# The determinant recurrence of an eigensolver's leaf sweeps moved from VectorE to ScalarE, with the ticks per sweep and the last graphs' products rearranged

**Profiler page.** The page is one execution under the profiler, slowest core; times in us unless marked ns, Lnnn a source line. Parts: engine busy times, 40 slices in busy tenths (PEclk is TensorE's granted clock), DMA queues, the critical chain, the costliest instruction groups (busy, mean ns, idle before and its releaser), DMA issues.

```text
span 3441.5 us, 51520 instructions
## 1 busy us (share of the span) xinstructions
PE 3026.2 (88%) x12398; PEld 2040.6 (59%) x12398; DVE 2804.8 (81%) x10477; ACT 1434.5 (42%) x4403; POOL 761.3 (22%) x2145
## 2 busy tenths in 40 slices
PE   5777966666644499999999999999999999999998
PEld 4666853333333366666666666666666666666665
DVE  6888679999999788877778778887778787888776
ACT  4777631111124144444444444444444444444443
POOL 1211113333333022221122221222112222222221
PEclk9999667776755699999999999999999999999999
DMA  3223210000001044444444444444444444444444
GB/s 102 84 85 85 73 40 1 1 1 1 1 15 43 30 136 151 150 155 151 152 151 150 155 152 151 153 150 153 153 151 152 150 152 154 151 153 152 147 151 139
DMA packets 408990, 385.71 MB, mean 112 GB/s; under 512 B 34367, under 2 KB 329347, under 8 KB 408691
## 3 DMA queue, kind: packets, MB, share of 16 engines
q1 hardware_dynamic: 408691, 382.41, 35.9%
HBM read 208.74 MB, written 173.54 MB: 111 GB/s over the span
## 4 chain that ended last, share of the span: by engine, by line
PE 70%; DVE 22%; ACT 4%; issue 3%; DMA 0%; SPq 0%; DVEq 0%; ACTq 0%; POOL 0%; POOLq 0%
PE ps_f L610 14%; PE ps_e L566 6%; PE ps_c L587 6%; PE ps_u L603 6%; PE ps_a L577 6%; PE ps_u L604 6%; PE ps_u L584 6%; PE ps_h L572 3%; PE ps_w L597 3%; PE ps_h L592 3%; PE ps_a L557 2%; PE ps_f L393 2%; DVE sb_hist L1273 1%; DVE sb_w_b L1264 1%; PE ps_f L400 1%
## 5 line engine op out<-in xcount | busy, mean ns | idle before, releaser
L1521 DVE STREAM_TRANSPOSE sb_turned_p<-sb_prob 128x512 f32<-128x512 f32 x512 | 549.1, 1113 | 47.7 <-POOL sb_prob L928 19.6
L610 PEld LDWEIGHTS ps_f<-sb_key,sb_x 121*128 121x128 f32 x2048 | 516.5, 323 | 93.9 <-issue 62.3
L772 ACT ACTIVATE sb_prob<-ps_f,sb_nmax 128x256 f32<-128x256 f32 x1024 | 474.7, 471 | 132.1 <-DVE sb_nmax L1553 132.1
L610 PE MATMUL ps_f<-sb_key,sb_x 121*128 121x256 f32 x2048 | 515.7, 395 | 0.4 <-ACT sb_key L801 0.3
L928 POOL TENSOR_TENSOR sb_prob<-sb_prob,sb_rinv 128x512 f32<-128x512 f32 x256 | 267.6, 1045 | 847.2 <-DVE sb_rinv L1531 847.2
L1553 DVE TENSOR_REDUCE sb_nmax<-ps_f 128x4 f32<-128x1024 f32 x256 | 313.4, 1224 | 75.7 <-PE ps_f L610 62.5
L1516 DVE TENSOR_REDUCE sb_phi<-ps_a 128x256 f32<-128x512 f32 x256 | 177.0, 692 | 155.2 <-PE ps_a L577 140.4
L781 ACT ACTIVATE sb_h<-ps_h,sb_b 128x120 f32<-128x120 f32 x256 | 92.5, 361 | 503.3 <-PE ps_h L562 459.2
L584 PE MATMUL ps_u<-sb_x,sb_UTI 120*120 120x512 f32 x512 | 263.2, 595 | 5.5 <-DVE sb_xs L1548 5.5
L1535 DVE TENSOR_TENSOR sb_x<-ps_c,sb_b 120x512 f32<-120x512 f32 x256 | 177.1, 692 | 109.0 <-PE ps_c L587 98.1
L566 PE MATMUL ps_e<-sb_x,sb_gT 121*128 121x512 f32 x512 | 264.5, 599 | 0.4 <-DVE sb_x L1535 0.4
(11 more groups left out here) (476 smaller groups left out, 5990.6 us busy)
## 6 DMA issues: line engine op xcount, KB each, us to landing
prob_dram<-sb_turned_p SPq DMA_DIRECT2D x256, 512.0 KB, 3.0
sb_probT<-prob_dram SPq DMA_DIRECT2D x1024, 128.0 KB, 3.0
sb_xs<-in_x_dram SPq DMA_DIRECT2D x256, 240.0 KB, 3.3
out_dram<-sb_xs SPq DMA_DIRECT2D x128, 240.0 KB, 3.4
hw_dram<-sb_hwo SPq DMA_DIRECT2D x128, 60.0 KB, 1.6
sb_hw<-hw_dram SPq DMA_DIRECT2D x128, 60.0 KB, 2.6
sb_W<-in_L_gnn_W_dram SPq DMA_DIRECT2D x4, 256.0 KB
sb_b<-in_L_gnn_b_dram SPq DMA_DIRECT2D x2, 240.0 KB
```

Of the source, the lines that this page charges most:

```text
L610: last = mm(b_f[:, c * NPOOL:(c + 1) * NPOOL], x2[0:N + 1, Y % XB, c::ROWCH], key[:, Y % 2, :], start=True, stop=True)
L772: e = A(prob[:, Z % 2, c, :], b_f[:, c * NPOOL:(c + 1) * NPOOL], ACT.Exp, bias=nmax[:, Z % 2, c:c + 1], accum_out=rsum[:, Z % 2, c:c + 1])
L1521: V.transpose(turned_p[:, Z % 2, 4 * half:4 * half + 4, :].rearrange("p f (x c) -> p f c x", c=ROWCH), prob[:, Z % 2, :, half * 128:(half ...
```

**Starting point.**

| what | value |
|---|---|
| median of 3 runs | 3442.31 us |
| the profiled execution: time, span | 3443.29 us, 3441.5 us |
| busy over the whole span: PE, DVE, ACT, POOL | 3026.2, 2804.8, 1434.5, 761.3 us |
| from 700 to 800 us (rounds and sweeps): DVE | 93.88 us, 859 instructions |
| the same 100 us: PE, ACT, POOL | 71.07, 14.38, 34.51 us |
| the same 100 us: granted TensorE clock | 0.73 of full |
| from 1000 to 1050 us (pivots and sweeps): DVE, ACT, PE | 47.38, 21.61, 21.04 us |

**Computes.**

```python
Ln = dinv[:, None] * (jnp.diag(degv) - A) * dinv[None, :]
_, U = jnp.linalg.eigh(Ln)                       # 120 x 120
# per layer, h = relu(layernorm(x)):
agg = jnp.einsum('vn,bvd->bnd', U, features)     # features = h
h = jax.nn.relu(agg @ W1 + b1)
x = h @ W2 + b2
g_x, theta_x, phi_x = ...                        # 1x1 convolutions, two of them max-pooled
f_div_C = softmax(theta_x @ phi_x)
y = f_div_C @ g_x
z = batchnorm(wo @ y) + x
out = jnp.einsum('nv,bvd->bnd', U, z) + z        # added to the layer's input
```

**Change tried.** The recurrence `det[i] = D[i] * det[i+1] - E[i+1] * det[i+2]`, which VectorE ran in 29 ticks of a sweep, two per entry, becomes 15 steps on ScalarE: one activation `Identity` with the determinant as per-partition scale and the earlier product as per-partition bias, and one `Copy` with a per-partition scale for the next product. Each step waits for both activations of the step before. VectorE has 19 ticks without a sweep instruction of its own there, except the turning of the vectors, and then waits for ScalarE. A sweep has 44 ticks instead of 53, so that a round's 176 counting steps fill the ticks of four sweeps exactly. The last 17 graphs' products move to the rounds' sweeps, one graph in each of the first three sweeps of a round.

```diff
-        QS = 53
+        QS, BEFORE_DET, AFTER_DET = 44, 18, 7
...
         def beside_sweeps(k):
 
-            first = BESIDE + 3 * (k - ROUNDS * SWEEPS_ROUND)
-            return [g for g in range(first, first + 3) if BESIDE <= g < GRAPHS]
-
-        def beside_sweep(k, g):
-
-            for place, graph in enumerate(beside_sweeps(k)):
-                if 0 <= g - (15 + 12 * place) < 13:
-                    yield graph, g - (15 + 12 * place)
+            first = BESIDE + k - k // SWEEPS_ROUND
+            return [first] if k % SWEEPS_ROUND < SWEEPS_ROUND - 1 and first < GRAPHS else []
...
-                for graph, stage in beside_sweep(k, g):
-                    if stage == 3:
+                for graph in beside_sweeps(k):
+                    if g == 4:
                         turned_over(graph)
-                    elif stage == 7:
+                    elif g == 10:
                         times_W1(graph, range(NC))
...
+            LAST = n15 - 1
+
+            def determinant(k, i):
+
+                if i == LAST:
+                    act.sem_clear(S["detchain"])
+                    act.wait_ge(S["leafside"], k + 1)
+                    A(neg_e[:, :], DE[:, 1, 0:n15], ACT.Copy, scale=-1.0).then_inc(S["detchain"], 1)
+                act.wait_ge(S["detchain"], 2 * (LAST - i) + 1)
+                if i:
+                    A(det[:, i:i + 1], DE[:, 0, i:i + 1], ACT.Identity, scale=det[:, i + 1:i + 2],
+                      bias=neg_t[:, 1 - i % 2:2 - i % 2]).then_inc(S["detchain"], 1)
+                    A(neg_t[:, i % 2:i % 2 + 1], neg_e[:, i:i + 1], ACT.Copy, scale=det[:, i + 1:i + 2]).then_inc(S["detchain"], 1)
+                else:
+                    A(det[:, 0:1], DE[:, 0, 0:1], ACT.Identity, scale=det[:, 1:2], bias=neg_t[:, 1:2]).then_inc(S["leafdet"], 1)
...
+                elif BEFORE_DET <= g < BEFORE_DET + n15:
+                    determinant(k, LAST - (g - BEFORE_DET))
+                for graph in beside_sweeps(k):
+                    if g == 0:
                         mean(graph)
-                    elif stage == 1:
+                    elif g == 1:
                         squares(graph)
-                    elif stage == 2:
+                    elif g == 2:
                         centred(graph)
-                    elif stage == 6:
+                    elif g == 7:
                         turned(graph)
-                    elif stage == 12:
+                    elif g == QS - 6:
                         scaled(graph)
...
-                for i in range(LAST, -1, -1):
-
-                    if i == LAST:
-                        yield from q(copy(det[:, LAST:n15], Dscl[:, LAST:n15]), copy(de[:, i % 2, 1:2], Es[:, LAST:n15]),
-                                     V.reciprocal(C(11), C(11)), where(dbase[:, :], inwin2[:, :], dprev[:, :]))
-                        dve.sem_inc(S["leafside"], 1)
-                    else:
-                        yield from q(TT(de[:, i % 2, :], DE[:, :, i], det[:, i + 1:i + 2].to_broadcast([B, 2]), ALU.mult),
-                                     *(next(turning, ()) if i < LAST - 4 else ()))
-                        yield from q(TT(det[:, i:i + 1], de[:, i % 2, 0:1], de[:, 1 - i % 2, 1:2], ALU.subtract))
-
+                yield from q(V.reciprocal(C(11), C(11)), where(dbase[:, :], inwin2[:, :], dprev[:, :]))
+                dve.sem_inc(S["leafside"], 1)
+                for idle in range(QS - BEFORE_DET - AFTER_DET):
+                    yield from q(*(next(turning, ()) if idle >= 6 else ()))
+                dve.wait_ge(S["leafdet"], k + 1)
                 dve.wait_ge(S["leafsided"], k + 1)
                 yield from q(TT(det2[:, :], det[:, :], det[:, :], ALU.mult), TS(sgd[:, :], det[:, :], 0.0, -0.5, ALU.is_ge, ALU.add),
```

More of the change, by code:

```diff
@@ L159, in build @@
         undone, undone_int = sb("undone", B, 1), ctx.enter_context(nc.sbuf_tensor("sb_undone_int", [B, 1], I32))
-        root, unit, de = sb("root", B, 1), sb("unit", B, 1), sb("de", B, 2, 2)
+        root, unit = sb("root", B, 1), sb("unit", B, 1)
+        neg_e, neg_t = sb("neg_e", B, n15), sb("neg_t", B, 2)
         cs2, csr, csf = sb("cs2", B, 2, n15), sb("csr", B, 2, n15), sb("csf", B, 3, n15)
@@ L194, in build @@
             diagin diagrow vecs vecsT bars barsrow vecsT_sb overlap passin passout final finalT finalT_sb spectrum basis nsq nrt
-            leafq1 leafr1 leafq2 leafr2 leafq3 leafr3 leafcs leafz leafend leafflag leafmore leafov leafside leafsided leafbc revin revout sidechain lnchain bnchain
+            leafq1 leafr1 leafq2 leafr2 leafq3 leafr3 leafcs leafz leafend leafflag leafmore leafov leafside leafdet detchain leafsided leafbc revin revout sidechain lnchain bnchain
             bnscale woscaled wT wready
@@ L707, in _ @@
                     unit_root(k)
-                for graph, stage in beside_sweep(k, g):
-                    if stage == 0:
+                elif BEFORE_DET <= g < BEFORE_DET + n15:
+                    determinant(k, LAST - (g - BEFORE_DET))
+                for graph in beside_sweeps(k):
+                    if g == 0:
                         mean(graph)
-                    elif stage == 1:
+                    elif g == 1:
                         squares(graph)
-                    elif stage == 2:
+                    elif g == 2:
                         centred(graph)
-                    elif stage == 6:
+                    elif g == 7:
                         turned(graph)
-                    elif stage == 12:
+                    elif g == QS - 6:
                         scaled(graph)
@@ L743, in _ @@
                     unit_root(j + SWEEPS)
+                    for i in range(LAST, -1, -1):
+                        determinant(j + SWEEPS, i)
                     cosines(j + SWEEPS)
@@ L1099, in _ @@
             then(STT(Zl[:, :], eye2[:, 1], revs[:, :], eye2[:, 0], ALU.mult, ALU.add))
-            zero = [small, nots, csf, cs2, scos, ssin, DE, gA, gB, two2, pick, det2, Xe, Ye, snew, xw]
+            zero = [neg_t, small, nots, csf, cs2, scos, ssin, DE, gA, gB, two2, pick, det2, Xe, Ye, snew, xw]
             then(*[V.memset(t[(slice(None),) * len(t.shape)], 0.0) for t in zero],
```

**After the run.** Run time went up by 1.8%.

The changed kernel takes 3505.19 us (median of 4 runs, 3501.21 to 3508.29) against 3443.57 us for the kernel before (4 runs): a ratio of 1.0185, with a 95% interval of 1.0172 to 1.0199. It is slower by 62 us, 1.85%. The profiled execution has a span of 3499.4 us, 57.9 us more than before.

The account below looks back on a forecast made before the run. VectorE was taken as the sweeps' limit, with ScalarE's chain now setting the column: rounds +46 us, last six sweeps even, graphs perhaps 5 to 15 us more. It predicted 3483 us, range 3415 to 3535.

Parts of the forecast that it names:

- The step of the chain: ScalarE's determinant step and product, 0.40 and 0.29 us with about 0.09 us overlap: near 0.60 us per step.
- The column after: First copy to squaring in the rounds: 9.0 us of chain plus about 0.9 us for signs or differences, 9.9 us.
- The column's growth: Rounds' column, 9.9 us after, with about 12.0 us of a sweep of about 20.8 us taken to lie outside it before.
- Outside the column: Every tick holds a counting step: five more per sweep, raising the part outside the column from about 12.0 to 12.8 us.
- The graphs: The 17 graphs' work moves ahead of the shift's root in ScalarE's and TensorE's order: may add 5 to 15 us.
- The last six sweeps: Sweeps after the rounds: come out even; removing the graphs there gives back little.
- The sum: Whole kernel: 3483 us, with a round's sweep 22.7 us against about 20.8, 24 x 1.9 = +46 us.
- The way to the other side: Activations overlap to a 0.40 us step: column 7 us, sweep 19.8 us, time 3415 us; chance of faster 0.25.

**Why the prediction was right, and where it was right by luck.**

The sweeps are told here in three parts: the column, from the reciprocal ahead of the determinants to their squaring, and the stretches ahead of it and behind it. The rounds are the 24 sweeps beside the counting; the last six run beside the pivots.

**The main cause.** Moving the determinant recurrence to ScalarE replaced VectorE's chain, which had counting in its gaps, by a chain on ScalarE that takes longer than VectorE's chain and counting together. Of two kernels with 53 ticks and the graphs' products in the rounds, the one with VectorE's determinant took 3448.29 us, the one with ScalarE's 3506.19 us: 57.9 us between the medians for the move alone. Before, the rounds' column of 8.29 us held 14 entries of two operations each, 0.59 us per entry with a good half of the counting between them. VectorE's chain alone is shorter still, as the end of a fourth sweep's column shows, where no counting is left (kernel before: start, length in us):

```profile
569.95 0.15 DVE L1203 TENSOR_TENSOR sb_de<-sb_DE,sb_det 8x2 f32<-8x2 f32 x1
570.14 0.15 DVE L1205 TENSOR_TENSOR sb_det<-sb_de 8x1 f32<-8x1 f32 x1
570.32 0.17 DVE L1203 TENSOR_TENSOR sb_de<-sb_DE,sb_det 8x2 f32<-8x2 f32 x1
```

That is 0.37 us per entry. On ScalarE an entry takes 0.605 us with nothing between, and the column 10.09 us with the signs and differences that stand in its order. VectorE then waits: 110.4 us over 30 sweeps, 47.5 us of it in the six fourth sweeps, whose column grew most (6.84 to 10.05 us). With one of the two activations of a step left out, the step fell to 0.42 us, the column to 7.53 us, and the time to 3443.46 us, within 0.2% of the kernel before; with the ticks set back to 53 the time stayed at 3506 us. So the length of ScalarE's chain is the cause, shown by shortening it alone.

**The step of the chain, predicted at 0.60 us: right.** It was put together from 0.40 us for an activation with two per-partition operands, 0.29 us for one, and an overlap of 0.09 us. Measured are 0.385, 0.278 and about 0.095 us (the product starts 0.29 us after the determinant's step); the next step starts some 0.04 us after the product's end. By the Trainium skill's page "ScalarE: Activation LUTs" (section "What ACT_TABLE_LOAD costs") an activation with immediates takes 186 ns plus 0.833 ns an element, each per-partition pointer operand adds about 93 ns, and neighbours overlap by about 93 ns. The trace agrees: for one element that makes 373 and 280 ns as estimates, beside the measured 385 and 278.

**The column after, predicted at 9.9 us in the rounds: right, in part by luck.** It took 9.92 to 10.26 us. The forecast added 0.9 us for signs and differences to a chain of 9.0 us. Measured, the chain with nothing between is 9.54 us (last six sweeps), since its negated copy starts only 0.3 to 0.4 us behind the reciprocal; and the signs and differences, each of which lengthened a step by 0.2 to 0.45 us, make 0.55 us more.

**The column's growth, predicted at 1.1 us per sweep of a round: too low, 1.8 us measured.** The forecast took 12.0 us of a sweep to lie outside the column, from the columns of the first sweep and the last; with 20.8 us for a sweep that leaves 8.8 us for the column before. The mean in the rounds is 8.29 us, with 12.58 us outside, because a fourth sweep's column has little counting in it and takes 6.84 us.

**Outside the column, predicted 0.8 us more in every sweep for five more counting steps: the mean was near (0.63 us), the reason was wrong.** The second and third sweeps of a round grew by 0.6 and 0.4 us there. The fourth became 1.1 us shorter, because VectorE's wait for the counts went (10.2 us over the rounds before, 2.7 after). The first grew by 2.7 us, and that is for the most part the shift's root coming late, not counting. The counting steps were priced as if each cost VectorE its full issue time; that part of a counting step fits into the sweep's own waits would explain the smaller growth, but no run shows it by itself.

**The graphs, predicted to add 5 to 15 us: right.** Moved alone they cost 9 us. In the changed kernel the first sweeps of the rounds lose 2.6 us ahead of the column, 16 us in all, of which VectorE's wait for the root accounts for 14.9. With 53 ticks it was 1.4 us per first sweep, as with the graphs moved alone, so the rest comes with the 44 ticks; by what way is not shown. The timeline of TensorE and ScalarE at such a sweep's start, in the changed kernel:

```profile
673.84 2.06 PE L447 MATMUL ps_a<-sb_xg,sb_tab_ident 120*120 120x512 f32 x2 [4.08 <-DVEq L1251]
675.70 1.82 PE L448 MATMUL ps_a<-sb_lessd,sb_tab_ident 120*120 120x512 f32 x2
677.36 0.92 PE L447 MATMUL ps_h<-sb_xg,sb_tab_ident 120*120 120x448 f32 x2
678.11 0.91 PE L448 MATMUL ps_h<-sb_lessd,sb_tab_ident 120*120 120x448 f32 x2
678.86 0.57 PE L388 MATMUL ps_f<-sb_tab_ident,sb_h 120*128 120x120 f32 x4
```

```profile
679.47 0.57 ACT L641 ACTIVATE sb_aggT<-ps_f 128x480 f32<-128x480 f32 x1 [4.55 <-PE ps_f L388]
679.94 0.28 ACT L677 ACTIVATE sb_root<-sb_qc,sb_picked 8x1 f32<-8x1 f32 x1
```

The graph's transposes (L388) stand in TensorE's order behind the round's four point products; ScalarE sits 4.55 us in front of the graph's copy (L641), and the root (L677), which VectorE needs, stands behind that copy. Nothing about the graph is urgent, but it stands ahead of something that is.

**The last six sweeps, predicted even: too low by 7 us.** Their column did stay (9.52 and 9.54 us). But 478 pivot steps now go into 264 ticks instead of 318, and the stretches outside the column became 1.1 us longer per sweep. It is the chain that keeps the column from becoming shorter in exchange: with one activation per step left out it fell to 8.70 us, and the six sweeps took less than 2 us more than before. Taking the graphs out of these sweeps gave nothing back, as was expected.

**The sum, 3483 us: right in direction and mechanism, low in size, and near by luck.** It forecast +41 us and +62 us was measured. Its own terms make more than it says: +46 us for the rounds and 5 to 15 us for the graphs are +51 to +61 us, or 3493 to 3503 us, and nothing tells why the forecast is lower. In these terms the rounds were measured at +58 us with the graphs in it, and the last six sweeps, put at nothing, at +7 us. That the terms come so near is two errors that cancel: the columns of the rounds grew by 43.3 us where 26 were forecast, and what lies outside them by 15 us, nearly all of it the graphs' wait, where 19 for counting and 5 to 15 for the graphs were forecast.

**The way to the other side, a step of 0.40 us and 3415 us: its condition did not come about, and its price was too good.** When a step was brought to 0.42 us, the time was 3443 us, not 3415. The column did fall to 7.5 us, but a sweep with the graphs and the denser ticks takes 20.96 us, not 19.8. Even with no chain at all the time was 3425 us: the column then fell to 6.86 us, ended by VectorE's own counting and, in each round's fourth sweep, by GpSimd's side scalars, and the wait for the shift's root ahead of it took 18.8 us.

**What to carry to other kernels.**

A dependent chain on the busiest engine may be nearly free if the engine does other work in its gaps; before moving it, price one step of it on the other engine (for ScalarE: both activations with their per-partition operands, one behind the other) and compare that with the time per step *including* the filler, not with the busy time that it would free. Where there is no filler, compare it with the bare chain: here 0.605 us on ScalarE against 0.37 on VectorE. In an engine that works in order, place nothing that waits for a busy third engine ahead of a small operation on the critical path. And ask what ends the stretch next, and what the rest of the change costs: here leaving the chain out altogether gained 0.45%, because the rounds' columns fell by 34 us only, and the stretches ahead of them had grown by 24.5 us.

**What was not expected of the hardware.**

The code ahead of the sweeps is the same in all six kernels, one clearing of a small tile aside, but the sweeps began at times that differ by 7 us: at 495.3 us before, 489.2 after, 496.2 with one activation per step, 489.8 without the chain, 494.3 with 53 ticks and 490.0 with the graphs alone. The stretch from 300 to 400 us in two of them, the one with one activation per step and then the one without the chain (busy us and instructions of each engine, granted TensorE clock, DMA share, GB/s):

```profile
300.00:400.00 100.00, 88.87 (x493) 79.43 (x493) 71.99 (x469) 72.01 (x200) 17.97 (x49) 0.72 0.27 78
```

```profile
300.00:400.00 100.00, 83.06 (x518) 70.51 (x516) 75.70 (x495) 74.76 (x208) 19.29 (x52) 0.85 0.28 82
```

The mean granted clock is 0.72 in one and 0.85 in the other, and TensorE got less of the same program done in the 100 us (493 matmuls against 518). In stretches of 10 us the fall from the upper level (2.4 GHz) to a mixture with the lower one (1.2 GHz) shows at another time: at 300 to 310 us in the first (0.79), and not before 350 to 360 us in the second (1.00 up to there, then 0.66). What moves it is not shown. Over the six, a higher clock here mostly goes with earlier sweeps (0.78, 0.83, 0.72, 0.85, 0.80, 0.85 in the order above). The 7 us are some 0.2% of the time, and as the code there is the same they are taken as noise and not as an effect of the change; it is why the stages were compared from the sweeps' own starts, and why the difference of the two profiled spans (57.9 us) is smaller than the sweeps' growth (65.3 us).
